# First key and query tiles of chunk 1 ahead of batch 1's scores on TensorE

**Trace summary.** How to read it: one execution, slowest core, us unless ns; L and a number is a source line. 1 busy time by engine, 2 the same in 40 slices (tenths; PEclk the granted TensorE clock), 3 DMA queues, 4 the chain that set the end, 5 groups by cost and what they waited for, 6 DMA issues and landing times.

```text
span 494.9 us, 11482 instructions
## 1 busy us (share of the span) xinstructions
PE 466.8 (94%) x3921; PEld 394.7 (80%) x3921; DVE 366.6 (74%) x707; ACT 309.4 (63%) x877; POOL 174.2 (35%) x220
## 2 busy tenths in 40 slices
PE   6968989999999989899999999999999999999994
PEld 6856777877787767578888898988888888889893
DVE  3757677755966598776878878788787877887873
ACT  1667767766776666553666666666566756666661
POOL 7154524732276249463322213222232122320121
PEclk9998999999999999999999999999999999999998
DMA  8720111320033027707577777767867697677651
GB/s 234 184 68 19 46 40 35 101 85 19 2 101 85 19 62 213 188 15 193 151 226 251 225 243 223 250 207 245 273 191 237 200 291 235 220 228 247 187 181 33
DMA packets 59424, 77.36 MB, mean 156 GB/s; under 512 B 5612, under 2 KB 41034, under 8 KB 59384
## 3 DMA queue, kind: packets, MB, share of 16 engines
q1 hardware_dynamic: 54328, 66.92, 45.2%
q0 software_dynamic: 5056, 9.93, 6.7%
HBM read 67.76 MB, written 10.34 MB: 158 GB/s over the span
## 4 chain that ended last, share of the span: by engine, by line
PE 61%; DVE 12%; issue 10%; ACT 6%; POOL 5%; DMA 3%; DVEq 0%; ACTq 0%; SPq 0%; POOLq 0%
PE bank L1888 9%; PE gate_banks L2556 8%; PE up_banks L2556 8%; PE bank L1890 8%; PE bank L1889 8%; PE gate_banks L2558 4%; PE up_banks L2558 4%; PE bank L2001 3%; ACT pr L851 3%; DMA xt<-in_x 2%; PE bank L2011 2%; POOL xn L527 2%; ACT gu_hi L801 1%; PE gate_banks L1988 1%; POOL pn L546 1%
## 5 line engine op out<-in xcount | busy, mean ns | idle before, releaser
L1133 DVE TENSOR_TENSOR gu_lo<-staging,gu_hi 128x1024 fp32r<-128x1024 f32 x64 | 78.2, 1222 | 17.1 <-ACT gu_hi L801 16.4
L546 POOL TENSOR_TENSOR pn<-pr,inv 100x400 f32<-100x400 f32 x64 | 54.3, 854 | 84.7 <-DVE inv L1390 64.9
L2556 PE MATMUL gate_banks<-x_hl,gu_hi 128*128 128x448 f32 x256 | 83.4, 378 | 0.5 <-DVE x_hl L1133 0.5
L2556 PE MATMUL up_banks<-x_hl,gu_hi 128*128 128x448 f32 x256 | 82.9, 376 | 0.0
L801 ACT ACTIVATE gu_hi<-staging 128x1024 fp32r<-128x1024 f32 x64 | 67.2, 1052 | 4.8 <-DMA staging<-in_L_ffn_gate_w 3.2
L2558 PE MATMUL up_banks<-x_hl,gu_lo 128*128 128x224 f32 x256 | 68.2, 266 | 0.0
L2558 PE MATMUL gate_banks<-x_hl,gu_lo 128*128 128x224 f32 x256 | 68.2, 266 | 0.0
L801 ACT ACTIVATE wkv_hi<-qT 128x448 fp32r<-128x448 f32 x32 | 18.5, 578 | 69.7 <-DVE qT L1849 69.7
L2556 PEld LDWEIGHTS gate_banks<-x_hl,gu_hi 128*128 128x128 f32 x256 | 48.1, 188 | 6.2 <-DVE x_hl L1133 0.9
L2556 PEld LDWEIGHTS up_banks<-x_hl,gu_hi 128*128 128x128 f32 x256 | 48.1, 188 | 4.3
L1888 PE MATMUL bank<-wq_hi,wkv_hi 128*112 128x512 f32 x128 | 50.6, 396 | 0.8 <-DVE wkv_lo L1133 0.7
(11 more groups left out here) (298 smaller groups left out, 1107.2 us busy)
## 6 DMA issues: line engine op xcount, KB each, us to landing
staging<-in_L_ffn_gate_w SPq DMA_DIRECT2D x32, 512.0 KB, 5.7
staging<-in_L_ffn_up_w SPq DMA_DIRECT2D x32, 512.0 KB, 6.7
staging<-in_L_ffn_down_w SPq DMA_DIRECT2D x32, 512.0 KB, 4.2
x_rows<-x SPq DMA_DIRECT2D x8, 800.0 KB
xr<-in_x SPq DMA_DIRECT2D x16, 200.0 KB
xt<-in_x SPq DMA_DIRECT2D x3, 768.0 KB
staging<-in_L_xattn_Wq SPq DMA_DIRECT2D x1, 1024.0 KB, 7.9
x<-in_L_xattn_Wout SPq DMA_DIRECT2D x1, 1024.0 KB, 11.3
```

Source lines behind the costliest of these rows:

```text
L546: nc.gpsimd.tensor_tensor(pn[0:S, (c * NT + n) % DEEP], pr[0:S, n % 2], inv[0:S, n % HP].unsqueeze(2).to_broadcast([S, HP, S]), ALU.mult). ...
L1133: return nc.vector.tensor_tensor(dst, src, hi.bitcast(F32), ALU.subtract)
L2556: nc.tensor.matmul(pair[:, m, 0:2 * CAP], gu_hi[:, s, w, k, r], x_hl[:, :, k, 0:CAP], start=k == 0, stop=False, skip_group_check=True)
```

**Old kernel.**

- median of 3 runs: 498.67 us (497.8 to 500.5)
- profiled execution, first to last instruction: 494.9 us
- mean granted TensorE clock: 0.990
- TensorE busy: 466.8 us, 94%
- VectorE busy: 366.6 us, 74%
- ScalarE busy: 309.4 us, 63%
- GpSimd busy: 174.2 us, 35%

**Computes.**

```python
def _L0_xattn_ref(q, latent_kv, Wq, Wkv_expand, Wout):
    qp = q @ Wq.T
    kv = latent_kv @ Wkv_expand.T
    k, v = jnp.split(kv, 2, axis=-1)
    ...
    scores = jnp.einsum('bhqd,bhkd->bhqk', qh, kh) * inv_sqrt_d
    scores = jnp.where(causal, scores, jnp.finfo(scores.dtype).min)
    attn = jax.nn.softmax(scores, axis=-1)
    out = jnp.einsum('bhqk,bhkd->bhqd', attn, vh)
    ...
    return out @ Wout.T
x = x + jnp.tanh(g_xattn[0]) * _L0_xattn_ref(_layernorm(x, axis=-1), ctx_512, L0_xattn_Wq, L0_xattn_Wkv_expand, L0_xattn_Wout)
x = x + jnp.tanh(g_ffn[0]) * _L0_ffn_ref(_layernorm(x, axis=-1), L0_ffn_router_w, L0_ffn_gate_w, L0_ffn_up_w, L0_ffn_down_w)
```

**Modification.** Three engines' lists are reordered; no step is added, removed or altered. On TensorE chunk 1's first key tile and first query tile move ahead of the mask and scores of batch 1. On ScalarE the split of chunk 1's context moves ahead of the third group of exponentials, the key copy ahead of the fourth, and the query copy right behind the fourth. On VectorE the low parts of chunk 1's last tokens and of its context move ahead of the statistics of chunk 2.

```diff
--- before.py
+++ after.py
@@ -919,15 +919,15 @@
             split_token(1, 3)
             exponentials(0, 0)
             exponentials(0, 1)
+            split_context(1)
             exponentials(0, 2)
-            exponentials(0, 3)
-            split_context(1)
             keep_values(0, 1)
             keep_keys(1, 0)
+            exponentials(0, 3)
+            keep_queries(1, 0)
             exponentials(0, 4)
             exponentials(0, 5)
             exponentials(0, 6)
-            keep_queries(1, 0)
             exponentials(0, 7)
             split_token(2, 0)
             split_output(0, 0)
@@ -1463,20 +1463,20 @@
             row_max(0, 0)
             row_max(0, 1)
             row_max(0, 2)
+            split_token(1, 3)
+            row_max(0, 3)
+            inverse(0, 0)
+            inverse(0, 1)
+            split_context(1)
             stats(2, 0)
-            inverse(0, 0)
-            row_max(0, 3)
+            inverse(0, 2)
             stats(2, 1)
+            keep_turned(0, 0)
             stats(2, 2)
-            inverse(0, 1)
-            split_token(1, 3)
             stats(2, 3)
-            inverse(0, 2)
+            inverse(0, 3)
             tokens_norm(2, 0)
             tokens_norm(2, 1)
-            keep_turned(0, 0)
-            inverse(0, 3)
-            split_context(1)
             tokens_norm(2, 2)
             tokens_norm(2, 3)
             tokens_norm(2, 4)
@@ -2172,18 +2172,18 @@
             pe.wait_ge(x_lo_done.sem, x_lo_done.after(1, 4))
             turn_context(1)
             values(0, 1)
-            turn_probs(0, 0)
-            mask_scores(0, 1)
-            scores(0, 1)
             pe.wait_ge(c_lo_done.sem, c_lo_done.after(1, 1))
             key_tile(1, 0)
-            turn_probs(0, 1)
-            turn_probs(0, 2)
+            turn_probs(0, 0)
             pe.wait_ge(k_done.sem, k_done.after(1, 1))
             query_part(1, 0, 0)
             query_part(1, 0, 1)
             query_part(1, 0, 2)
             query_part(1, 0, 3)
+            turn_probs(0, 1)
+            mask_scores(0, 1)
+            scores(0, 1)
+            turn_probs(0, 2)
             turn_probs(0, 3)
             turn_probs(0, 4)
             turn_probs(0, 5)
```

**Predicted.** TensorE was taken not to be the limit around the change, its context transpose waiting for VectorE. Terms +1.0 - 0.4 - 0.3 = +0.3 us, passed on unchanged, gave 499.0 us, range 496.3 to 501.5 us.

**Effect.** Run time went up by 0.83%.

The changed kernel takes 502.17 us (median of 20 runs, 499.85 to 506.29), the kernel before 497.75 us (20 runs, 495.41 to 501.39). The ratio is 1.0083, 95% interval 1.0064 to 1.0103: slower by 0.83%, some 4.1 us (the two medians lie 4.4 us apart). Executions of one kernel spread by 6 us, so times are compared by medians, and stages by traces. The changed kernel's profiled execution took 502.01 us, with a span of 500.4 us against 494.9 us before.

What follows compares the result with a forecast made beforehand.

Steps and rivals of the forecast that it cites:

- The idle stretch of 4.77 us: TensorE before batch 1's context transpose: VectorE's low part near 34.5 us, some 3.1 us sooner, the transpose and values following.
- the removed idle time: On TensorE: the idle time taken out ahead of the context transpose returns as waits for exponentials, so little reaches the end.
- Batch 1's scores 1.0 us later: On TensorE: scores stand behind key tile, its copy and query tile (matmuls 2.45 us), so start about 1.0 us later.
- batch 0's weighing 0.3 us later: On TensorE, where batch 0's weighing starts: the sum +1.0 - 0.4 - 0.3 = +0.3 us.
- the sum gave back 0.4 us: On ScalarE: the query copy of 0.52 us leaves exponentials 4 to 7, about 0.4 us net of overlap.
- Its way to a faster kernel: TensorE at full clock, most of the 4.77 us idle stays removed: about 495.5 us; faster by over 0.5% given 0.15.
- The delay passed on unchanged: From batch 0's weighing to the end: the +0.3 us stays the same, since the queues behind keep their order.
- the case for a lost clock: TensorE's query tile partly at half clock: shift about +2 us; slower by over 0.5% given 0.17.

**Why the prediction was wrong.**

The forecast was next to no change, 499.0 us within 496.3 to 501.5 us; the kernel took 502.17 us, 0.83% more than before. The forecast added 0.3 us to 498.67 us, the median of three runs; 20 runs put the kernel before at 497.75 us, so its starting point was 0.9 us too high, by chance on the side of the result.

**The main cause.** The change puts chunk 1's first query tile ahead of batch 1's scores. The exponentials of these scores then begin later (45.42 us of the span instead of 43.79 us), and TensorE, whose other work has been used up, waits 2.44 and 0.67 us for the probabilities. Behind this waiting the granted clock falls to half (1.2 instead of 2.4 GHz) for the second time. The work from batch 0's weighing (the product of its probabilities with its values) to batch 1's, none of which was moved, takes 14.52 us instead of 12.42 us. With extra matmuls, whose output nobody reads, in these waits alone, the clock stayed at full behind them, that work took 12.30 us, and the kernel took 498.53 us, a ratio of 0.9997 to the kernel before (0.9969 to 1.0025); about 0.2% of this gain arises far behind the stage and is not explained. With the query tile alone, and its copy, put back behind the scores, and no extra matmul, it took 498.54 us (0.9998; 0.9963 to 1.0032), so the other steps moved on ScalarE and VectorE do not cost the 0.83%.

**The sum in the traces, up to batch 1's weighing, +3.98 us.** Marks are counted from the start of the transposition of chunk 1's last tokens, and each kernel has one profiled execution. With extra matmuls in the idle stretches, of the new order and of the old one, both run this stage at full clock, and the new order is 1.05 us behind the old one (27.76 against 26.71 us). Half clock costs the new order 3.87 us (31.63 against 27.76) and the old one 0.94 us (27.65 against 26.71): 1.05 + 3.87 - 0.94 = 3.98. Of the 3.87 us, 1.66 lie ahead of batch 0's weighing (17.11 against 15.45) and 2.21 behind it (14.52 against 12.31).

**The idle stretch of 4.77 us: right.** It was forecast that VectorE's low part would run near 34.5 us and the stretch ahead of the context transpose shrink by 3.1 us, and that the removed idle time would return as waits for exponentials. The low part ran at 34.48 us, the transpose came 3.25 us sooner from the token transposition (2.08 against 5.33 us), and behind the scores stood 3.11 us of waiting where there had been 0.61 us.

**Batch 1's scores 1.0 us later, batch 0's weighing 0.3 us later: near at full clock, wrong at the clock that was granted.** With both idle stretches of the new order filled by extra matmuls, batch 1's masks, with which its scores begin, came 0.98 us and batch 0's weighing 0.22 us later than in the kernel before. The second is in part luck: the sum gave back 0.4 us because the query copy leaves the run of exponentials, but before, that copy ran only at 47.73 us, behind the groups that batch 0's weighing waits for (the transpose of the last of them had begun at 47.71 us), so it held up nothing there. As granted, it was 2.29 and 1.88 us: the shorter pause did not keep the clock up, and five matmuls of the query tile ran at half clock (0.54 to 0.70 us each, against 0.34 to 0.45 us at full). The prediction named this case, sized it at 2 us, and left it out of its sum. Its way to a faster kernel, full clock behind the shorter pause, does not show either: at full clock throughout this stage batch 1's weighing was still 0.11 us later than before (27.76 against 27.65 us).

**The delay passed on unchanged: the step that failed.** The sum took the shift at batch 0's weighing, +0.3 us, as the shift at the end, and the waits that return for the exponentials stood in it at nothing. But behind these waits the clock falls, and the 2.21 us that this costs stand in no term of the sum; nor did the case for a lost clock hold a second fall. Between the two weighings the delay grew by 2.10 us. With that, the case sized at 2 us would have come to about 4 us, against 3.98 us measured.

**The wait that the profile names.** The wait of 2.44 us is put down to VectorE's copy of turned probabilities. With that copy moved ahead of the row maxima, a wait of 2.47 us stood one transposition later, and the kernel still took 501.06 us (1.0027 to 1.0088 of the kernel before). So that copy is not what costs the time.

**What stays open.** The profiled pair differs by 5.37 us at the end, 1.39 us more than at batch 1's weighing. Most of this lies between the last two weighings of the attention half (9.36 us after, 7.82 us before), where the profiled execution of the changed kernel shows a further half-clock stretch near 214 us (granted clock 0.62 and 0.53 in two windows of two us). Such a stretch does not need the new order: with the old order and its idle stretch filled the granted clock was 0.50 from 214 to 220 us. Whether the change brings such stretches about more often was not tried. Open is also why the kernels with extra matmuls gain about 1.0 us between the fifth and the sixth weighing (13.01 us against 14.03 us before).

**What to carry to other kernels.**

When work is moved into an idle stretch, look at the stretch that it leaves behind: there the engine has nothing to bridge its next wait with. In this kernel the idle stretch on TensorE had two prices, the wait and the half clock behind it, and the second was paid by work that was not moved (2.21 us behind waits of 3.11 us). Before taking a named wait for its cause, ask what would end last if that releaser came at once. And when extra work is put in as a probe, compare the traces beyond the stage too: here it also changed a place far behind (about 1.0 us).

**What was not expected of the hardware.**

The clock fell though no single wait was as long as the 4.77 us of before: in the changed kernel TensorE was idle 2.44 us, busy about a us with transposes, idle 0.67 us, and the granted clock was 0.66 in the window 48 to 50 us and 0.50 in the next. Not every wait has this effect: before, TensorE waited 1.39 us near 67 us, and the granted clock of 66 to 68 us was 1.00. The Trainium skill, "TensorE: Matmul & The Clock Gate", section "HAM oscillation — how this bites in real kernels", describes the same effect for a kernel that waits for its transfers: the waits take the clock down, and the burst behind each starts slow. The traces here agree, with waits for another engine in place of transfers: 14.52 us against 12.30 us for the same work. The waits here, 2.44 and 0.67 us, are shorter than the 3 to 5 us or so that the Trainium skill gives there for its kernel.

Extra matmuls whose output nobody reads, put where TensorE would wait, gave back more than they cost: with eleven in each of the two idle stretches the changed kernel went from a ratio of 1.0083 to 0.9975 (0.9948 to 1.0001), of which about 0.2% arises far behind them. Half-clock stretches were not equally long: the first one lasted from about 35 to 42 us in the profiled executions before and after, and from about 38 to 48 us in that of the kernel with the query tile put back; whether the order or the execution makes the difference is not shown.
